# Eight-core macaron block: the row of softmax sums spread over 16 partitions by a DMA in slots 0 to 2, and transposed once instead of sixteen times

### What does this kernel compute?

```python
x = L0_attn_hidden_states                       # (4, 1024, 128)
x = x + 0.5 * ffn(layernorm(x))                 # 8 experts, 512 wide, top 2 of 8 gated
x = x + attention(layernorm(x))                 # 16 heads of 64, 4 key/value heads, causal
x = x + 0.5 * ffn(layernorm(x))

# attention
scores = einsum('bhqd,bhkd->bhqk', q, k) * 64 ** -0.5 + causal
probs = softmax(scores, axis=-1)
out = einsum('bhqk,bhkd->bhqd', probs, v)       # then (B, S, 16*64) @ Wo.T
```

### What was edited?

In slots 0 to 2 SP starts a DMA, once all four parts of the row are there, that lays the 16 pieces of 128 sums on 16 partitions (in the tile `above`); one transpose of 16 x 128 then stands where sixteen of 1 x 128 stood. Slot 3 is as before. The four items of the finish are placed one or two steps later in slots 0 to 2, but for the `out` of slot 2. ACT's wait before it writes a row again is on the DMA. The copies of queries for slots 2 and 3 on SP's queue now stand between the moves.

```diff
-FINISH = ([STEP_AT + 12, STEP_AT + 14, STEP_AT + 14, STEP_AT + 15],
-          [STEP_AT + 28, STEP_AT + 30, STEP_AT + 30, STEP_AT + 32],
-          [STEP_AT + 52, STEP_AT + 54, STEP_AT + 54, STEP_AT + 60],
+FINISH = ([STEP_AT + 13, STEP_AT + 15, STEP_AT + 15, STEP_AT + 16],
+          [STEP_AT + 30, STEP_AT + 32, STEP_AT + 32, STEP_AT + 34],
+          [STEP_AT + 53, STEP_AT + 56, STEP_AT + 56, STEP_AT + 60],
...
+        head_sums = above[0:HEADS].rearrange("h t a b -> h (t a b)")[:, 0:P]
...
             act.wait_ge(pv_done, n + 1)
             if i >= 2:
-                act.wait_ge(*done("sums", i - 2))
+                act.wait_ge(sums_moved, 16 * (i - 1))
...
             elif x.kind == "sums":
-                pe.wait_ge(sums_taken, KV_HEADS * (x.a + 1))
-                one = ident[SUMS_AT:SUMS_AT + 1, SUMS_AT:SUMS_AT + 1]
-                for h in range(HEADS):
-                    last = nc.tensor.transpose(dst[:, h:h + 1], sums_row(x.a)[:, h * P:(h + 1) * P], one)
+                if x.a < SLOTS_Q - 1:
+                    pe.wait_ge(sums_moved, 16 * (x.a + 1))
+                    last = nc.tensor.transpose(dst[:, 0:HEADS], head_sums, ident[0:HEADS, 0:HEADS])
+                else:
+                    pe.wait_ge(sums_taken, KV_HEADS * SLOTS_Q)
+                    one = ident[SUMS_AT:SUMS_AT + 1, SUMS_AT:SUMS_AT + 1]
+                    for h in range(HEADS):
+                        last = nc.tensor.transpose(dst[:, h:h + 1], sums_row(x.a)[:, h * P:(h + 1) * P], one)
...
+        def move_sums(sp, i):
+            sp.wait_ge(sums_taken, KV_HEADS * (i + 1))
+            if i >= 1:
+                sp.wait_ge(*done("sums", i - 1))
+            sp.dma_start(head_sums, sums_row(i)).then_inc(sums_moved, 16)
...
-                for i in range(2, SLOTS_Q):
-                    copy_queries(sp, i)
+                for i in range(SLOTS_Q - 1):
+                    move_sums(sp, i)
+                    if i + 2 < SLOTS_Q:
+                        copy_queries(sp, i + 2)
```

More of the change, by code:

```diff
@@ L419, in macaron_kernel @@
         lo_done_dve = sem("lo_done_dve")
+        sums_moved = sem("sums_moved")
         sums_taken, out_taken = sem("sums_taken"), sem("out_taken")
```

### What did one profiled run look like?

The page is one execution under the profiler, slowest core; times in us unless marked ns, Lnnn a source line. Parts: engine busy times, 40 slices in busy tenths (PEclk is TensorE's granted clock), DMA queues, the critical chain, the costliest instruction groups (busy, mean ns, idle before and its releaser), DMA issues.

```text
span 311.0 us, 5100 instructions; the slowest of 8 cores (309.0 to 311.0 us)
## 1 busy us (share of the span) xinstructions
PE 295.6 (95%) x1638; PEld 233.5 (75%) x1638; DVE 231.9 (75%) x581; ACT 200.7 (65%) x417; POOL 161.1 (52%) x153
## 2 busy tenths in 40 slices
PE   8789999999999999889999999989999999999995
PEld 5567788888887876567787677657776679999994
DVE  4779799979567879867998888705457548898674
ACT  2645655454976643589758956889879965655551
POOL 2455656451454676612747766788656641451032
PEclk9999999899999999899999999999999999999999
DMA  5993514003011701003000300000000030001600
GB/s 161 280 312 105 161 61 166 28 0 138 2 68 50 153 3 52 18 1 68 1 2 1 70 0 3 0 3 0 2 0 2 11 127 2 1 2 10 146 1 19
DMA packets 11098, 17.35 MB, mean 56 GB/s; under 512 B 2048, under 2 KB 6592, under 8 KB 10816
## 3 DMA queue, kind: packets, MB, share of 16 engines
q1 hardware_dynamic: 10080, 16.58, 18.8%
q10 hardware_dynamic: 992, 0.44, 0.5%
HBM read 14.56 MB, written 0.33 MB: 48 GB/s over the span
## 4 chain that ended last, share of the span: by engine, by line
PE 70%; ACT 10%; DVE 9%; POOL 5%; issue 4%; DMA 1%; ACTq 0%; POOLq 0%; DVEq 0%
PE ps L998 7%; PE ps L999 6%; PE ps L1003 6%; PE ps L1073 6%; PE ps L1159 5%; PE ps L1161 5%; PE ps L1160 5%; PE ps L1186 5%; PE ps L1187 4%; PE ps L1217 4%; PE ps L1221 4%; PE ps L1218 4%; PE ps L1101 2%; DVE h_lo_f L862 2%; ACT probs_hi L608 2%
## 5 line engine op out<-in xcount | busy, mean ns | idle before, releaser
L515 POOL TENSOR_TENSOR probs_lo<-probs,probs_hi 128x512 fp32r<-128x512 f32 (+1 forms) x69 | 80.4, 1175 | 49.6 <-ACT probs_hi L608 29.1
L588 ACT ACTIVATE h_hi_f<-ps 128x512 fp32r<-128x512 f32 (+1 forms) x128 | 62.2, 492 | 58.8 <-PE ps L1003 58.5
L862 DVE SCALAR_TENSOR_TENSOR h_lo_f<-ps,h_hi_f 128x256 fp32r<-128x256 f32 (+1 forms) x115 | 60.8, 535 | 16.4 <-ACT h_hi_f L588 15.8
L607 ACT ACTIVATE probs<-ps 128x512 f32<-128x512 f32 x80 | 44.8, 560 | 23.7 <-PE ps L1191 11.6
L608 ACT ACTIVATE probs_hi<-ps 128x512 fp32r<-128x512 f32 x80 | 44.7, 559 | 0.0
L814 DVE CUSTOM_DVE_ANT_0 ps<-ps,mask_q 128x512 f32<-128x512 f32 (+1 forms) x64 | 39.6, 651 | 1.9 <-PE ps L1073 1.7
L1186 PE MATMUL ps<-q_both,k_twice 128*128 128x512 f32 x80 | 30.8, 384 | 1.5 <-ACT probs_hi L608 1.4
L1217 PE MATMUL ps<-probs_hi,v_hi 128*66 128x512 f32 x80 | 31.1, 389 | 0.0
L1073 PE MATMUL ps<-k_twice,q_both 128*128 128x512 f32 (+1 forms) x96 | 29.7, 384 | 0.9 <-DVE neg_max L814 0.5
L1187 PE MATMUL ps<-q_max,k_low 65*128 65x512 f32 x80 | 30.0, 375 | 0.0
L1221 PE MATMUL ps<-probs_lo,v_hi 128*66 128x512 f32 x80 | 29.9, 374 | 0.0
(11 more groups left out here) (214 smaller groups left out, 735.0 us busy)
## 6 DMA issues: line engine op xcount, KB each, us to landing
gate_all<-gate_rows SPq DMA_DIRECT2D x8, 512.0 KB, 4.3
w_later<-in_w SPq DMA_DIRECT2D x8, 256.0 KB, 7.4
q_max<-q_both SPq DMA_DIRECT2D x4, 512.0 KB, 5.9
gate_all<-gate_rows SPq DMA_DIRECT2D x8, 256.0 KB, 6.5
raw<-in_w SPq DMA_DIRECT2D x7, 256.0 KB, 7.1
w_last_f<-in_w_last SPq DMA_DIRECT2D x7, 256.0 KB, 8.4
raw<-in_wq SPq DMA_DIRECT2D x1, 512.0 KB, 4.9
shared<-in_wo SPq DMA_DIRECT2D x1, 512.0 KB, 3.7
```

Source lines behind the costliest of these rows:

```text
L515: ops.tensor_tensor(now.probs_lo[:, n % ATT_LAG, some], now.probs[:, n % ATT_LAG, some], now.probs_hi[:, n % ATT_RING, some].bitcast(F32), ...
L588: nc.scalar.activation(now.h_hi[c // HALVES][:, ring(m), 0:width], hidden_bank(m)[:, 0:width], ACT.Relu).then_inc(relu_done, 1)
L607: nc.scalar.activation(now.probs[:, n % ATT_LAG, some], bank[SCORE_BANKS[n % 2]][:, some], ACT.Exp, scale=SCALE)
L862: nc.vector.scalar_tensor_tensor(out=now.h_lo[c // HALVES][:, ring(m), 0:width], in0=hidden_bank(m)[:, 0:width], scalar=0.0, in1=now.h_hi[ ...
```

### What were the times without the change?

| What | Value |
|---|---|
| median of 3 runs (lowest to highest) | 313.03 us (312.73 to 313.35) |
| the profiled execution, time and span | 312.91 us, 311.0 us |
| spans of the eight cores | 309.0 to 311.0 us |
| busy share of the span: PE, DVE, ACT, POOL | 95%, 75%, 65%, 52% |
| chain that ended last: PE, ACT, DVE | 70%, 10%, 9% |
| sixteen transposes of slot 0: start, next PE work | 149.96, 151.03 us |
| of slot 1 | 178.39, 179.47 us |
| of slot 2 | 215.42, 216.49 us |
| PE and DVE busy in 147 to 158 us | 11.00 and 10.38 of 11 us |

### Faster or slower?

The kernel needs nearly the same time, 0.45% more.

The changed kernel takes 314.63 us (median of 5 runs, 314.0 to 314.88) against 313.03 us before (median of 5, 312.73 to 313.35): the ratio is 1.0045, 95% interval 1.0029 to 1.0060, that is 1.6 us slower. The profiled execution took 314.63 us with a span of 312.8 us on its slowest core, core 0.

A forecast was written before the change was run, and what follows sets the result against it. PE was taken to bound the attention where the change acts. The terms -2.9 + 0.2 + 0.1 + 0.5 + 0.9 = -1.2 us made 311.8 us, predicted between 310.3 and 313.3 us.

The forecast's parts named there:

- Sixteen transposes cost 1.07 us and one costs 0.1 us, a saving of 1.0 us a slot: On PE at the finish of slots 0 to 2: each slot gives about 1.0 us, three give 2.9 us.
- In slot 2 only 0.2 us of it is lost: At the finish of slot 2: ACT is nearly as full as PE, so 0.2 us of the saving is lost.
- PE is never idle in slot 0, so its saving counts there: From the finish of slot 0 to that of slot 1: PE time taken out comes off the end nearly in full.
- The DMA costs about 0.1 us: Before the single transpose: the DMA lands at about 151.3 us, PE comes at about 151.7 us; 0.1 us counted.
- The later projection costs 0.5 us in slot 0 and 0.9 us in slot 1: With `out` one step later in slot 0, two in slot 1, PE waits 0.5 and 0.9 us for ACT's exponentials.
- a counter-case of small chance: ACT's stand starves POOL, DVE holds the peaks' banks, DMA 1 us late: stalls 3.6 us, 313.7 us; slower: 0.12.

### Why was the prediction wrong?

The change made the kernel 1.6 us slower (1.0045, interval 1.0029 to 1.0060), where 1.2 us faster was forecast. The attention ends each slot of 128 queries with placed items on PE: the transposes of the row of sums, the spreads of the reciprocals, and the output projection. The main cause of the loss is the later output projection. ACT's first copy of a slot's values into `oT` waits for the projection of the slot before, and ACT works in order, so the exponentials behind that copy wait too, and PE waits for them. With the changed kernel's places kept and only a second tile given to the values of slot 1, the kernel lost this wait and ran at 0.9984 of the kernel before, 1.9 us less than the change. With the projection and the spreads put back to their old steps the same DMA and single transpose gave 0.9971. The places without the DMA gave 1.0186.

The cost of the later projection was forecast at 1.4 us, and measured it is 1.92 us. The larger part of the 2.5 us between the forecast and the steps is elsewhere, in PE time that was counted as saved and was not: about 1.1 us in slot 2 and 0.9 us in slot 0.

Point by point:

- **Sixteen transposes cost 1.07 us and one costs 0.1 us, a saving of 1.0 us a slot.** In the steps the sixteen cost 1.25 us and the one 0.36 us, so PE has 0.89 us less to do. A little mis-sized.
- **In slot 2 only 0.2 us of it is lost.** This step failed. The sixteen transposes of slot 2 had been free: they ran at step 52 while ACT did the row of sums, its copies (0.59 and 0.77 us) and the exponentials of the next scores, which on core 4 were ready at 216.37 us when PE came to those scores at 216.44 us. Taken away, PE waits 1.02 us for the same exponentials, and the single transpose, a step later, is pure cost. Slot 2 gives no 0.8 us; it costs 0.33 us. With slot 2 put back as before this cost was 0.00 us. The busy shares around it (24.09 of 25 us for PE, 21.47 for ACT) did not show which of the two ends last at this one place.
- **PE is never idle in slot 0, so its saving counts there.** This step failed as well. DVE was busy 10.38 of the 11 us from 147 to 158 us and reads what PE's peaks (the matmuls for the row maxima) write. At the changed places sixteen transposes or one make 0.02 us of difference in slot 0; without ACT's wait slot 0 ended 0.04 us behind, though PE had 0.89 us less to do. At the old places 0.61 us of the 0.89 us was lost, and taking 0.94 us of multiplications off DVE brought back 0.32 us. That part is shown by the run. Of the other 0.29 us the trace of that run shows 0.19 us: PE's spreads stood for DVE's copy of the reciprocals, which took 1.28 us there and 0.72 us before. No run took this stretch away.
- **The DMA costs about 0.1 us.** In the changed kernel PE shows no wait for it, so the step held, with less room than the sum gave it: 149.3 us and 1.7 us make 151.0 us and not 151.3 us, and in slot 0 it took 1.9 to 2.2 us and landed only 0.1 to 0.4 us before PE's transpose.
- **The later projection costs 0.5 us in slot 0 and 0.9 us in slot 1.** The mechanism was right and the size too small: the second tile gave back 0.79 and 1.13 us. Of the missing 0.5 us about 0.2 is a second, short wait that was not counted: ACT is still behind when PE comes to the scores after the next, at step 18 (0.12 us) and step 36 (0.10 us). The rest is the first wait, longer than estimated.

The sum as measured: -0.89 + 0.93 (the saving that did not arrive, by the traces at DVE's pace) + 0.79 in slot 0, -0.95 + 1.13 in slot 1, +0.33 in slot 2, together 1.34 us, as the steps show. The forecast had DVE's part only inside a counter-case of small chance (slower: 0.12), and slot 2's saving lost only for 0.2 us.

### What carries over to other kernels?

An operation on the busiest engine is worth its time only where nothing else ends at the same moment: look, at each place, for what the next instruction would have waited for without it; in slot 2 sixteen transposes were free. When an item is placed later to give a DMA time, find who waits for the item, and what that engine does next in order: here one copy of ACT, held one step in slot 0 and two in slot 1, cost 1.92 us, more than the transposes saved. The DMA only needed the transpose later; the projection could stay where it was. How much later is a matter of room: with the transpose of slot 1 one step later instead of two, the DMA landed after 2.55 to 2.86 us instead of 1.8 us on 4 of the 24 cores in three profiles, and each of these cores gained 0.11 to 0.15 us in slot 1 where the others gained 0.9 to 1.0 us (one of the three kernels had less DVE work in slot 0 and one had slot 2 as before).

### What did the runs show of the hardware?

DVE's copy 128x1024 fp32 of the reciprocals takes 0.69 us while POOL is idle. When it starts while POOL's subtraction runs, it ends about 0.55 us after POOL does and so takes 0.71 to 1.64 us, as in the timeline of core 0 of the changed kernel:

```profile
152.46 1.30 POOL L517 TENSOR_TENSOR probs_lo<-probs,probs_hi 128x512 fp32r<-128x512 f32 x1 [0.25 <-ACT probs_hi L610]
...
153.03 1.28 DVE L826 COPY inv_wide<-inv 128x1024 f32<-128x1024 f32 x1
```

POOL ends at 153.76 us and the copy at 154.31 us. When the copy starts first, it keeps its 0.69 us and POOL's subtraction is the one that takes longer, 1.70 us instead of 1.28 us, as on core 4 of the kernel before:

```profile
217.30 0.69 DVE L824 COPY inv_wide<-inv 128x1024 f32<-128x1024 f32 x1
217.43 1.70 POOL L515 TENSOR_TENSOR probs_lo<-probs,probs_hi 128x512 fp32r<-128x512 f32 x1 [1.96 <-ACT probs_hi L608]
```

The Trainium skill, in "SBUF — State Buffer", section "SBUF: two separate sides", says that VectorE in a two-port mode and GpSimd take their shared port pair as an exclusive lock for a whole instruction, and that the one that starts first has it; both timelines agree. So what the copy costs DVE depends on where it falls against POOL: at the same step of slot 0 it took 1.28 us behind the single transpose and 0.69 us behind the sixteen.

With the new places and sixteen transposes, three of eight cores fell in slot 2 from 2.4 to 1.2 GHz (granted clock 1.00, then 0.50) after a wait of PE of 1.02 us and during or after the sixteen transposes behind it; two lost 3.1 us by it and one 1.6 us. The five other cores did the same work and stayed at 1.00. The profiled execution of the changed kernel has the same wait and a single transpose behind it, and no core's clock fell there.
